# Row sums of four attention heads in four column tiles, their inverse spread by transfers

**Profiler page.** One profiled execution on the slowest core, in us unless ns is written; L12 is line 12 of the kernel. 1 busy time (PEld: TensorE's weight loads), 2 busy tenths in 40 slices (PEclk: granted clock), 3 DMA queues, 4 the chain that ended last, 5 costly groups with the idle time before them and its releaser, 6 DMA issues.

```text
span 1155.6 us, 17885 instructions
## 1 busy us (share of the span) xinstructions
PE 1082.7 (94%) x5456; PEld 712.2 (62%) x5456; DVE 837.5 (72%) x1255; ACT 552.6 (48%) x811; POOL 739.9 (64%) x404
## 2 busy tenths in 40 slices
PE   3889994699999999999999999999999999999997
PEld 3889993455566656655566556565655565556453
DVE  7999955767767776878687868786878687867632
ACT  4646551144454444545454545454545454545553
POOL 3466541156866685768576857685758575858675
PEclk8999997689999999999999999999999999999999
DMA  5523123664527452745274527452745274525400
GB/s 196 196 97 131 70 74 99 144 168 107 112 49 181 100 116 53 175 96 130 55 172 97 130 57 170 97 130 60 168 97 129 62 166 98 127 64 128 105 16 18
DMA packets 86427, 128.37 MB, mean 111 GB/s; under 512 B 27498, under 2 KB 45420, under 8 KB 85872
## 3 DMA queue, kind: packets, MB, share of 16 engines
q1 hardware_dynamic: 86384, 127.85, 45.4%
HBM read 22.43 MB, written 16.78 MB: 34 GB/s over the span
## 4 chain that ended last, share of the span: by engine, by line
PE 75%; DVE 5%; issue 2%; SPq 1%; DMA 1%; POOL 1%; ACT 0%; DVEq 0%; POOLq 0%; ACTq 0%
PE a_bank_o L1268 20%; PE a_bank_s L1254 12%; PE a_bank_m L1229 10%; PE a_bank_s L1255 10%; PE a_bank_f L1165 8%; PE a_bank_f L1194 7%; PE a_bank_d L1279 5%; PE a_bank_f L1182 2%; DVE a_straight L1022 2%; DVE a_mx L1045 2%; DVE a_ks L1037 1%; DMA a_swapped<-a_qs 1%; POOL a_psum L861 0%; DVE a_q L1001 0%; ACT a_p L964 0%
## 5 line engine op out<-in xcount | busy, mean ns | idle before, releaser
L1045 DVE TENSOR_REDUCE a_mx<-a_bank_m 128x2 f32<-128x1024 f32 x251 | 306.3, 1220 | 214.8 <-PE a_bank_m L1229 214.0
L964 ACT ACTIVATE a_p<-a_bank_s 128x1024 f32<-128x1024 f32 x256 | 262.6, 1026 | 358.4 <-PE a_bank_s L1255 343.0
L861 POOL TENSOR_TENSOR a_psum<-a_psum,a_p 128x1024 f32<-128x1024 f32 x128 | 309.2, 2415 | 23.5 <-ACT a_p L964 17.8
L857 POOL TENSOR_TENSOR a_psum<-a_p 128x1024 f32<-128x1024 f32 x64 | 157.3, 2457 | 249.4 <-PE a_bank_d L1279 130.6
L1268 PE MATMUL a_bank_o<-a_p,a_v 128*64 128x512 f32 x1024 | 252.6, 609 | 0.1
L1254 PE MATMUL a_bank_s<-a_q,a_k 68*128 68x512 f32 x512 | 219.5, 429 | 2.7 <-DVE a_mx L1045 1.4
L1255 PE MATMUL a_bank_s<-a_q,a_k 128*128 128x512 f32 x512 | 204.0, 399 | 0.0
L1229 PE MATMUL a_bank_m<-a_k,a_q 66*128 66x512 f32 x502 | 166.1, 412 | 23.6 <-DVE a_mx L1045 16.6
L1254 PEld LDWEIGHTS a_bank_s<-a_q,a_k 68*128 68x128 f32 x512 | 97.0, 189 | 135.1 <-issue 85.7
L1268 PEld LDWEIGHTS a_bank_o<-a_p,a_v 128*64 128x64 f32 x1024 | 63.8, 137 | 121.0 <-issue 118.0
L1229 PEld LDWEIGHTS a_bank_m<-a_k,a_q 66*128 66x128 f32 x502 | 90.7, 192 | 56.7 <-DVE a_mx L1045 29.5
(11 more groups left out here) (158 smaller groups left out, 1636.9 us busy)
## 6 DMA issues: line engine op xcount, KB each, us to landing
a_q<-a_qs SPq DMA_DIRECT2D x128, 256.0 KB, 4.4
a_swapped<-a_qs SPq DMA_DIRECT2D x128, 128.0 KB, 2.3
a_q<-a_qs SPq DMA_DIRECT2D x128, 128.0 KB, 2.3
a_k<-a_ks SPq DMA_DIRECT2D x96, 128.0 KB, 4.0
kept_xT<-scratch_xt SPq DMA_DIRECT2D x8, 1024.0 KB, 5.2
x<-in_x SPq DMA_DIRECT2D x8, 512.0 KB, 4.1
scratch_xt<-xTh SPq DMA_DIRECT2D x8, 512.0 KB, 4.5
scratch_xt<-xTl SPq DMA_DIRECT2D x8, 512.0 KB, 5.2
```

The costliest lines, as they stand in the source:

```text
L857: pool.tensor_tensor(psum[:], p[:, 0], p[:, 1], ALU.add).then_inc(psum_done, 1)
L861: pool.tensor_tensor(psum[:], psum[:], p[:, kt], ALU.add).then_inc(psum_done, 1)
L964: act.activation(p[:, kt], bank_s[:], ACT.Exp).then_inc(exp_done, 1)
L1045: dve.tensor_reduce(mx[:, parity, 2 * i:2 * i + 2], bank[:], axis=AX.X, op=ALU.max).then_inc(max_done, 1)
```

**Starting point.**

| of the profiled execution | value |
|---|---|
| time, and its span in the trace | 1157.43 us, 1155.6 us |
| TensorE busy over the span | 1082.7 us (94%) |
| TensorE, VectorE, ScalarE, GpSimd busy, 850 to 950 us (four steps) | 98.35, 73.78, 49.73, 72.66 us |
| TensorE granted clock in that stretch | 1.00 (2.4 GHz) |
| DMA engines busy in that stretch | 0.48 |
| GpSimd's wait for `row_sums` before a first add to `psum` | 130.6 us, 46 times |

**Task.**

```python
xn = layernorm(x)                          # x: (8, 512, 256)
q = rope(xn @ Wq)                          # 16 heads of 64
k, v = rope(xn @ Wk), xn @ Wv              # 4 heads of 64, each shared by 4 query heads
a = softmax(q @ k.T / 8 + slope * (key position - query position))
x = x + (a @ v) @ Wo + mod_ffn(xn)         # mod_ffn: top half of the tokens by a router score
```

**Modification.** The row sums of all four heads of a group are made by one call of `row_sums` a step, each head in a column tile of 32 partitions of `bank_d`, from ones of 32 columns. Ln, Exp and the Newton step then run once a step on that bank, and write the refined inverse to `rden`. Eight transfers of 32 partitions by 512 elements copy it to `swapped` (the buffer of the rotated queries), so that each head's inverse lies on its 64 partitions. VectorE multiplies it into the raw outputs in place, in `o`, which has three slots. `psum` grows to four heads; `rden` is one of its quarters. The negated maxima move into free partitions of `k1`.

```diff
-    cos, sin, ident, ones = kept.cos, kept.sin, kept.ident, sb("ones", [P, HD])
+    cos, sin, ident, ones = kept.cos, kept.sin, kept.ident, sb("ones", [P, 32])
-    nmh, nml = sb("nmh", [P, P], F32R), sb("nml", [P, P], F32R)
+    nmh, nml = k1[MAX_ROW:P, 0, 0:P], k1[MAX_ROW:P, 1, 0:P]
-    psum = sb("psum", [P, 2, L])
+    psum = sb("psum", [P, G, L])
-    rden, o_raw, o = sb("rden", [P, L]), sb("o_raw", [P, L]), sb("o", [P, 2, L])
+    rden, o = psum[:, 2], sb("o", [P, 3, L])
 # sync engine
         def swap_queries(f):
             sp.wait_ge(q_mul, 4 * (f + 1))
+            if f > 3:
+                sp.wait_ge(o_done, 2 * (f - 3))
+        def spread_inverse(s, summed):
+            sp.wait_ge(newton_done, s + 1)
+            sp.wait_ge(q_sum, 2 * summed)
+            for h in range(G):
+                for row in (0, 32):
+                    at = (h % 2) * HD + row
+                    sp.dma_start(swapped[at:at + 32, h // 2], rden[32 * h:32 * h + 32]).then_inc(spread_in, 16)
...
                 if rotates(b, g):
                     place_q1(s + 2, (g + 2) % KV, 0)
+                if s > 0:
+                    spread_inverse(s - 1, min(s + 3, STEPS))
 # GpSimd, add_weights
+            sums = psum[:, 0:2] if u < TT else psum[:, 2:4]
-                if past(r, 1):
-                    pool.wait_ge(den_mm, r)
-                pool.tensor_tensor(psum[:], p[:, 0], p[:, 1], ALU.add).then_inc(psum_done, 1)
+                if past(s, 1):
+                    if u < TT:
+                        pool.wait_ge(den_mm, s)
+                    else:
+                        pool.wait_ge(spread_in, SPREAD_IN * s)
+                pool.tensor_tensor(sums, p[:, 0], p[:, 1], ALU.add).then_inc(psum_done, 1)
 # ScalarE, body
-                    if u == 2 and (past(b, 1) or g > 0):
-                        invert(2 * s - 1)
+                    if u == 1 and (past(b, 1) or g > 0):
+                        invert(s - 1)
                     if u == 4 and (past(b, 1) or g > 0):
-                        output_hi(2 * s - 1, 1, (2 * g - 1) % OT, *before)
+                        for half in range(2):
+                            output_hi(2 * s - 2 + half, raw_slot(g - 1, half), (2 * g - 2 + half) % OT, *before)
-                    if u == 6:
-                        invert(2 * s)
 # VectorE
+        def newton(s):
+            dve.wait_ge(rden_done, s + 1)
+            dve.tensor_tensor(bank_d[:], bank_d[:], rden, ALU.mult).then_inc(first_done, 1)
+            dve.wait_ge(first_done, s + 1)
+            dve.scalar_tensor_tensor(out=rden, in0=bank_d[:], scalar=-2.0, in1=rden, op0=ALU.add,
                                      op1=ALU.mult).then_inc(newton_done, 1)
+        def normalize(s, g):
+            dve.wait_ge(spread_in, SPREAD_IN * (s + 1))
+            for half in range(2):
+                raw = o[:, raw_slot(g, half)]
+                dve.wait_ge(raw_done, 2 * s + half + 1)
+                dve.scalar_tensor_tensor(out=raw, in0=swapped[:, half], scalar=-1.0, in1=raw, op0=ALU.mult,
+                                         op1=ALU.mult).then_inc(o_done, 1)
 # body
-                    if u == 3 and (past(b, 1) or g > 0):
-                        normalize(2 * s - 1, 1)
+                    if u == 2 and (past(b, 1) or g > 0):
+                        newton(s - 1)
+                    if u == (4 if g == 2 else 3) and (past(b, 1) or g > 0):
+                        normalize(s - 1, g - 1)
-                    if u == 7:
-                        normalize(2 * s, 0)
 # TensorE
-        def row_sums(r, transposed):
-            pe.wait_ge(psum_done, 3 * (r + 1))
+        def row_sums(s, transposed):
+            pe.wait_ge(psum_done, 6 * (s + 1))
...
-            for j in range(2):
-                last = pe.matmul(bank_d[j * HD:(j + 1) * HD], ones[:], psum[:, j], start=True, stop=True)
+            for h in range(G):
+                last = pe.matmul(bank_d[32 * h:32 * h + 32], ones[:], psum[:, h], start=True, stop=True)
```

More of the change, by code:

```diff
@@ L592, in phase_two @@
     AHEAD = 5
+    MAX_ROW = 96
     Wqh, Wql, Wkh, Wkl, Wvh, Wvl = kept.Wqh, kept.Wql, kept.Wkh, kept.Wkl, kept.Wvh, kept.Wvl
     Woh, Wol = sb("Woh", [P, PAIRS, D], F32R), sb("Wol", [P, PAIRS, D], F32R)
-    cos, sin, ident, ones = kept.cos, kept.sin, kept.ident, sb("ones", [P, HD])
+    cos, sin, ident, ones = kept.cos, kept.sin, kept.ident, sb("ones", [P, 32])
     slopes = sb("slopes", [P, H])
@@ L635, in phase_two @@
     ln_done, rden_done, first_done, newton_done = sem("ln_done"), sem("rden_done"), sem("first_done"), sem("newton_done")
+    spread_in = sem("spread_in")
     o_done, oh_done, ol_done = sem("o_done"), sem("oh_done"), sem("ol_done")
@@ L639, in phase_two @@
     SWAP_IN, Q1_IN, Q2_IN, K1_IN, K2_IN, V_IN, MAX_IN = 16 * 4, 16 * 2, 16 * 4, 16, 16 * 2, 16, 16 * 2
+    SPREAD_IN = 16 * 2 * G
     def is_last(b):
@@ L673, in holds_values, with sums_unit, raw_slot @@
         return not is_last(b) or (g, u) in ((0, 2), (0, 3), (0, 6), (0, 7), (1, 1), (2, 6), (2, 7), (3, 1))
-    def odd_sums(g):
+    def sums_unit(g):
         return 1 if g % 2 == 0 else 0
-    def even_sums(g):
-        return 5 if g % 2 == 0 else 6
+    def raw_slot(g, half):
+        return 2 if half else g % 2
     CONSTANTS = 16 * 2
@@ L827, in _ @@
             body(b)
+        spread_inverse(STEPS - 1, STEPS)
         store_out(B - 1)
@@ L844, in lo_keys, with output_lo @@
                                ALU.subtract).then_inc(k_lo, 1)
-        def output_lo(r, half, slot):
+        def output_lo(r, raw, slot):
             pool.wait_ge(oh_done, r + 1)
-            pool.tensor_tensor(ol[:, slot], o[:, half], oh[:, slot].bitcast(F32), ALU.subtract).then_inc(ol_done, 1)
+            pool.tensor_tensor(ol[:, slot], o[:, raw], oh[:, slot].bitcast(F32), ALU.subtract).then_inc(ol_done, 1)
         def add_weights(s, u):
             n, kt, r = UNITS * s + u, u % TT, 2 * s + u // TT
+            sums = psum[:, 0:2] if u < TT else psum[:, 2:4]
             if kt == 1:
                 pool.wait_ge(exp_done, n + 1)
-                if past(r, 1):
-                    pool.wait_ge(den_mm, r)
-                pool.tensor_tensor(psum[:], p[:, 0], p[:, 1], ALU.add).then_inc(psum_done, 1)
+                if past(s, 1):
[4 more added lines that the diff above has]
+                pool.tensor_tensor(sums, p[:, 0], p[:, 1], ALU.add).then_inc(psum_done, 1)
             elif kt > 1:
@@ L860, in add_weights @@
                 pool.wait_ge(psum_done, 3 * r + kt - 1)
-                pool.tensor_tensor(psum[:], psum[:], p[:, kt], ALU.add).then_inc(psum_done, 1)
+                pool.tensor_tensor(sums, sums, p[:, kt], ALU.add).then_inc(psum_done, 1)
         for n in range(2):
@@ L873, in body @@
                     if u == 5 and (past(b, 1) or g > 0):
-                        output_lo(2 * s - 1, 1, (2 * g - 1) % OT)
+                        output_lo(2 * s - 2, raw_slot(g - 1, 0), (2 * g - 2) % OT)
                     add_weights(s, u)
+                    if u == 5 and (past(b, 1) or g > 0):
+                        output_lo(2 * s - 1, raw_slot(g - 1, 1), (2 * g - 1) % OT)
                     if u == 2 and rotates(b, g):
                         lo_queries(s + 2, g % 2, 0)
-                    if u == 3 and (past(b, 1) or g > 0):
-                        output_lo(2 * s - 2, 0, (2 * g - 2) % OT)
                     if u == 3 and g == 2 and not is_last(b):
@@ L887, in _ @@
         batches(pool, body)
-        output_lo(2 * STEPS - 2, 0, OT - 2)
-        output_lo(2 * STEPS - 1, 1, OT - 1)
+        output_lo(2 * STEPS - 2, raw_slot(KV - 1, 0), OT - 2)
+        output_lo(2 * STEPS - 1, raw_slot(KV - 1, 1), OT - 1)
     @block.scalar
@@ L915, in values, with output_raw, invert, output_hi @@
                            ACT.Copy).then_inc(v_done, 1)
-        def output_raw(r):
+        def output_raw(s, g, half):
+            r, back = 2 * s + half, 2 if half else 4
             act.wait_ge(pv_mm, TT * (r + 1))
[L920 to L933, removed]
+            if past(r, back):
+                act.wait_ge(ol_done, r - back + 1)
+            act.activation(o[:, raw_slot(g, half)], bank_o[:], ACT.Copy).then_inc(raw_done, 1)
+        def invert(s):
+            act.wait_ge(den_mm, s + 1)
+            act.activation(rden, bank_d[:], ACT.Ln).then_inc(ln_done, 1)
+            act.wait_ge(ln_done, s + 1)
+            act.activation(rden, rden, ACT.Exp, scale=-1.0).then_inc(rden_done, 1)
+        def output_hi(r, raw, slot, b, g):
             act.wait_ge(o_done, r + 1)
@@ L938, in output_hi @@
                 act.wait_ge(wo_mm, 2 * TT * b)
-            act.activation(oh[:, slot], o[:, half], ACT.Copy).then_inc(oh_done, 1)
+            act.activation(oh[:, slot], o[:, raw], ACT.Copy).then_inc(oh_done, 1)
         for n in range(2):
@@ L965, in body @@
                     if u == 0 and (past(b, 1) or g > 0):
-                        output_raw(2 * s - 1)
+                        output_raw(s - 1, g - 1, 1)
```

(52 more changed lines are left out.)

2 lines of the change are left out of this document (1 added, 1 removed).

**Effect.** Change in run time: +12.1%.

The changed kernel takes 1299.89 us, the median of 4 runs (1298.72 to 1301.36), against 1159.8 us before: a ratio of 1.121, 95% interval 1.119 to 1.1229. It is 140 us slower. The profiled execution has a span of 1297.7 us and a mean granted clock of 0.917, where the one before had 0.975.

A forecast was written before the change was run, and what follows sets the result against it. The prediction took TensorE's time, and what makes TensorE wait, as the bound. Its sum was 1159.8 - 20 (row sums) + 3 (VectorE's stalls) + 4 (end), with some microseconds back from GpSimd: about 1144 us, range 1131 to 1160.

The forecast's parts named there:

- What bounds the kernel: Attention half: TensorE is the limit, busy 98.35 of 100 us over four steps at full clock; other engines have slack.
- The row sums: Row sums on TensorE's path: 64 calls, some 58 us, become 32 calls of 1.2 us, 38 us; 20 us saved.
- The rival that the tiles run two after two: Row sums: a call takes 1.9 us, 32 cost 61 us, kernel 1170 us; slower was given 0.12 in all.
- The step that failed: Before normalizing, VectorE may stand still one or two microseconds and hold up a maximum now and then; 3 us added.
- issue of eight: Between inverse and product: issuing eight transfers, added to a 2.3 us landing, with no figure of its own.
- The price of one wait: VectorE's stalls before normalizing: 3 us in all over the 32 steps, partly paid by VectorE's freed time.
- Some microseconds back since GpSimd no longer waits in mid-step: GpSimd in mid-step: its wait goes away, giving some microseconds back, with no exact figure.
- The end, 4 us more: After the last row sums: transfers of about 3 us are exposed and both pairs wait for them; 4 us added.

**Why the prediction was wrong.**

The change was forecast to make the kernel 16 us faster; it made it 140 us slower. The main cause is the spreading of the inverse by eight transfers a step, and above all VectorE's wait for it: between the Newton step and the product VectorE stands idle for 148 us in 32 steps, 4.6 us in the mean. With all eight transfers issued and VectorE not waiting for them the kernel took 1199.9 us in place of 1299.9, and with the transfers left out 1209.0 us. With them left out and two moves in the order (the Newton step one unit later in one of four groups, GpSimd's second low part ahead of an addition) it took 1141.9 us, and with the transfers in and the same two moves 1301.6 us. A second cause, the changed order of the units, is worth 61 us without the transfers; with them in, mending it brought nothing.

- **What bounds the kernel, "so only TensorE's time counts, and what makes TensorE wait".** Right, and the second half decided. A quarter of VectorE's time was free on average, but it works its queue in order: while it waits for the product, the maxima behind it wait, and TensorE's transposition of the maxima waits for them, nine times and 16.3 us in all over 500 to 900 us, where it never did before. An idle wait of 4.6 us can't be filled from slack spread over the step. The stretch from 850 to 950 us, read as four steps, holds three and a half of 29.0 us each; no term of the sum used the number.
- **The row sums, "four tiles of 32 columns run side by side", 1.2 us a call, 20 us saved.** Right, and on the safe side: the call takes 1.00 us for four heads, where it took 0.86 to 1.01 us for two, so 58 - 32 x 1.00 = 26 us of the chain are freed. The Trainium skill says in "TensorEngine Tiling (Array Packing)", section "Tiling Modes", that 128 rows by 32 columns make four independent tiles; the trace agrees, eight matmul records in 1.00 us. The rival that the tiles run two after two, 1.9 us a call and 1170 us in all, is out.
- **The step that failed: "VectorE may stand still for one or two microseconds before it normalizes ... 3 us in all over the 32 steps".** The landing was sized rightly (2.3 us taken, 2.0 us measured). The "issue of eight" was named but hardly priced: for the end of the kernel the sum takes "about 3 us" for the transfers with their issue, so 0.7 us for the eight issues. One queue issues them one after the other, 0.6 us each, so that the way through the transfers is 5.0 + 2.0 us, and VectorE stands for 4.6 us a step where one or two were taken. The row for it was in the trace of the kernel before, where four transfers of the rotated queries took 2.44 us to issue (start, us):

```profile
713.51 2.44 SPq L700 DMA_DIRECT2D a_swapped<-a_qs  x4
```

- **What counts in the transfers.** The same bytes in two transfers brought 1224.7 us, an eighth of the bytes in eight transfers left 1291.4 us, each in a single run: the number of issues counts, and hardly the bytes. The queue held for 5 us a step did little harm where VectorE didn't wait (1199.9 us). It did some where the order of the units was mended and the transfers kept: TensorE then stopped for up to 2.5 us, 7.4 us over 500 to 900 us, for keys that the queue places behind the eight.
- **The price of one wait, "3 us in all".** Even a stop of one or two microseconds was not cheap, since the clock wasn't in the sum. Over 500 to 900 us TensorE's idle time rose by 26 us, and the mean clock fell from 1.00 to 0.92, which weighs another 32 us: after a stop of 2.08 us that ended at 872.6 us half clock was granted for most of the time from 874 to 878 us. So a stop was paid about twice. Of the 32.8 us that TensorE stood idle in this stretch, 16.3 stand behind the product, 9.4 come from the changed order (what the two moves took away), and most of the rest are the stops of the kernel before.
- **"Some microseconds back since GpSimd no longer waits in mid-step."** Not seen. Its wait for the row sums before a first addition fell from 130.6 to 48.3 us, but GpSimd wasn't what TensorE waited for, and it then waited for others.
- **The changed order, not looked at at all.** Without the transfers it costs 61 us by itself (1203.4 against 1141.9 us). The Newton step came to stand in VectorE's fullest unit, where TensorE stopped for 3.0 us instead of the 1.65 us of before; moving it alone brought 21 us. GpSimd's second low part came one addition too late for the output projection, with stops of 1.3 and 1.6 us; moving it as well brought another 41 us. The changed kernel has the same stops, but with the transfers in, mending both brought nothing (1301.6 us): other stops, those for the keys above all, took their place.
- **The end, 4 us more.** It is some 10 us more: from the last row sums to the end of the span 12.8 us before (1142.8 to 1155.6) and 22.8 us after (1274.9 to 1297.7). The transfers, taken at about 3 us, hold VectorE for 6.4 us there.

**What to carry to other kernels.**

Price a handover through transfers as it came out here: issues x 0.6 us, one after the other on a queue, plus one landing of about 2 us. Then look at which in-order engine stands still for it, what is queued behind that engine, and what the same queue has to place behind the transfers. The Trainium skill has the general form in "DMA: Bandwidth & Descriptors", section "Rules for kernel authors": issue early, compute, and wait late. Here the wait stood one or two units behind the issue, and a program in which VectorE didn't wait took 100 us less. When operations are merged, look also at the unit they move to: an engine that is free for a quarter of the time can have one unit without any room, and a stop of TensorE often costs its clock on top. Two causes can hide each other: here the order was worth 61 us without the transfers and nothing with them, which only the four combinations show.

**What was not expected of the hardware.**

- The time to issue a transfer from the sync queue doesn't follow its size: 4.99 us for eight of 64 KB and 4.99 us for eight of 8 KB, 1.12 us for two of 256 KB. The landing grows slowly: 1.8, 2.0 and 2.5 us for 8, 64 and 256 KB.
- A product of two SBUF operands on VectorE took 688 ns in the median in the changed kernel, where it came late, and up to 2896 ns, 1706 ns in the median, in the kernel without transfers, where it came early enough to run beside GpSimd's additions; with one operand from PSUM it took 680 to 691 ns in all 64 cases. Yet taking this away brought only 6 us, since VectorE could afford it.
- In these runs the length of a stop of TensorE doesn't tell whether its clock falls. In the kernel before, four stops of 1.65 us over 500 to 900 us left the granted clock at 1.00. In the changed kernel 14 of the 15 stops of 1 us or more in that stretch were followed by half clock; one of 1.10 us, at 804 us, was followed by about half clock (0.52 and 0.63) from 806 to 810 us. Stops of 3.0 us were followed by half clock for some 6 us in the kernel without transfers, all three of them; in the kernel that issued the transfers without waiting it was one of three, with 1.00 for the first 4 us after the other two. Its mean clock was 0.99 against 0.96, with nearly the same idle time (19.7 and 18.9 us of 400). What decides it isn't settled by these runs.
